# A decoder block with 8 experts on one core: expert tiles of 256 rows instead of 128, with the hidden layer computed already turned

## The chip, the cores and the metric

The kernel runs on one core of one Trainium2 chip. The metric is the device time of one execution in microseconds (us), here the median of three timed executions. In what follows PE is TensorE (PEld its weight loads), ACT is ScalarE, DVE is VectorE, POOL is GpSimd and SP is SyncE, which issues most of the DMAs.

## What is computed

Three residual layers on 4096 rows of 256 numbers (16 sequences of 256): a retention layer, cross attention over a context, and a feed-forward layer in which each row goes to 2 of 8 experts. Only the last is touched by the change:

```
logits = router(t)                       # t = layernorm(x), 4096 x 256
idx    = the 2 largest of 8; w = softmax over these two
eh = silu(t @ ew1[e] + eb1[e])           # 256 -> 512
eo = eh @ ew2[e] + eb2[e]                # 512 -> 256
y  = t + sum over the two experts of w * eo
```

For the inputs used here (seed 0) the experts get 651, 882, 2228, 1181, 354, 919, 873 and 1104 rows, 8192 in all. Cut into tiles that belong to one expert each, that is 68 tiles of 128 rows or 36 tiles of 256 rows.

## The kernel before

The first phase loops over the 16 sequences: retention, cross attention and router. For each row POOL scatters a copy, with the row's number, weights and experts beside it, into a slot array in HBM (`slot_in`, line 1766), in which each expert has a region of its own. When all rows are there, DVE computes a table `tab` for `FT` tiles (lines 1344 to 1370): expert, first slot row, and how many earlier tiles' scatters must have landed before a tile may add to the output. `FT` is fixed when the program is built: 72, the most that could be needed, rounded up to a multiple of four. Tiles past the real ones read a padding block and add to padding rows behind the output; the table makes each of those wait for every tile before it. A padding block is also written behind each expert's last row, by DMAs from SP and ACT (line 506, line 1667).

Every product is done in float32 at PE's faster reading of it, with each operand split in two: a high part (a rounded copy, made on ACT) and a low part (the operand less its high part, made on DVE). Three products stand for one: high x high, high x low, low x high (`PAIRS`). For the experts' weights both parts are made ahead of the second phase, in `high_weights` on ACT and `low_weights` on DVE (line 1202), 16 blocks of 128x1024; the last three of DVE's stand behind the table, at the end of the first phase.

The second phase takes tiles of 128 slot rows, one after the other, on two slots of every buffer. The engines each run a loop of their own, four tiles a pass, and wait for each other by semaphores. For tile i, PE turns the rows (`turn_rows`, line 879), multiplies them by the first layer with the rows as the stationary operand and 512 weight columns as the moving one (`hidden`, 6 products), turns the result back (`turn_hidden`, line 898, 4 turns) and multiplies by the second layer (`output`, 12 products of 256 columns). DVE adds the first bias (`add_hidden`, hsum), makes low parts (`low_rows`, `low_hidden`), adds the second bias (`add_out`, ysum), picks each row's weight and number (`pick_weight`, `number`). ACT makes high parts (`high_rows`, `high_hidden`), applies Silu (hid) and multiplies by the routing weight (`weigh`, yo). POOL adds the 128 finished rows to the output by an indirect DMA (`add_tile`, line 1806), and counts up `freed`, which lets DVE and ACT write the buffers yi and yo again. In a step, PE works on the turned rows of tile i+1, hidden of i, turned hidden of i-1 and output of i-2:

```
turn_rows(i + 1, half + slot, 1 - slot)
hidden(i, experts[k], slot)
turn_hidden(i - 1, 1 - slot)
output(i - 2, experts[k - 2] if k > 1 else expert(i - 2), slot)
```

An engine that needs the tile's expert as an address loads it from `tab` into a register (`expert(i)`), an instruction in its own queue.

Of the kernel before, what the change touches and what calls it, by code (L numbers as in the profile page):

```python
# [5 lines left out]
P = 128  # L6
# [32 lines left out]
CAP = B * T + P  # L39
FT = (TOPK * B * T + E * (P - 1)) // P  # L40
FT += -FT % 4
CONSTS = 18
EARLY = 5
ROWS = E * CAP + P
# [21 lines left out]
def build(nc, x, ctxT, maskrow, maskcol, wqkT, wvT, wgT, wpT, decay, wsT, bsk, bsv, wtT, bt, woT, bo,  # L66
# [11 lines left out]
    with ctx:  # L78
# [11 lines left out]
        pad = sb("pad", [P, ROW])  # L90
# [147 lines left out]
        w12 = s2("w12", [P, E, 2, 2, KD * H], f32r)  # L238
        bias = s2("bias", [P, E * (H + D)])
        xt = s2("xt", [P, 2, ROW])  # L240
        xT = s2("xT", [P, 2, 2, KD * P], f32r)
        hid = s2("hid", [P, 2, H])
        hsum = s2("hsum", [P, 2, H])
        ysum = s2("ysum", [P, 2, D])
        hT = s2("hT", [P, 2, 2, KH * P], f32r)
        yo = s2("yo", [P, 4, D])
        w_part = s2("w_part", [P, 2, TOPK])
        w_tile = s2("w_tile", [P, FT])
        id_tile = s2("id_tile", [P, FT])
        yi = s2("yi", [P, 4], u32)  # L250
# [74 lines left out]
        hT_f = sem("hT_f")  # L325
# [8 lines left out]
        hsum_s = sem("hsum_s")  # L334
# [60 lines left out]

        def hold(eng):

            eng.sem_inc(held, 1)
# [19 lines left out]
        def _(sp):  # L418
# [6 lines left out]
            def load_x(b):  # L425
# [15 lines left out]
                      (iota_t[:], iota_t_in), (parity[:], parity_in), (lowrow[:], lowrow_in)]  # L441
# [44 lines left out]
            for e in range(EARLY):  # L486
                weights(e)
            store_x2(B - 2)
            sp.wait_ge(xa_used, B)
            sp.wait_ge(*x_read(B - 1, X_Y))  # L490
            weights(5)
            sp.wait_ge(x_filled, x_item(B - 1, X_V1))
            weights(6)
            sp.wait_ge(x_filled, x_item(B - 1, X_S[1][3]))
            weights(7)
            sp.dma_start(out[B * T:B * T + P, :], pad[:, 0:D]).then_inc(padded, 16)
            sp.dma_start(slot_in[E * CAP:ROWS, :], pad[:]).then_inc(padded, 16)
            sp.wait_ge(x_filled, x_item(B - 1, X_O))
            sp.dma_start(bias[:, 0:E * H], eb1.partition_broadcast(P)).then_inc(bias_in, 16)
            sp.dma_start(bias[:, E * H:], eb2.partition_broadcast(P)).then_inc(bias_in, 16)  # L500
# [3 lines left out]
            for e in range(0, E, 2):  # L504
                at = sp.value_load(run_i[0:1, e:e + 1], min_val=e * CAP, max_val=e * CAP + B * T)
                sp.dma_start(slot_in[bass.ds(at, P), :], pad[:]).then_inc(padded, 16)
# [5 lines left out]
            def load_tile(i, slot):  # L512
                at = sp.value_load(tab[0:1, 1, bass.ds(i, 1)], min_val=0, max_val=ROWS - P)
                sp.dma_start(xt[:, slot, :], slot_in[bass.ds(at, P), :]).then_inc(xt_in[slot], 16)
# [3 lines left out]
            for i in range(2, 4):  # L518
                sp.wait_ge(xT_f, done(i - 2))
                sp.wait_ge(picked, i - 1)  # L520
                load_tile(i, i % 2)
            with sp.Fori(2, FT // 2) as h:
                for slot in range(2):
                    i = 2 * h + slot
# [4 lines left out]
                    load_tile(i, slot)  # L529
# [3 lines left out]
        def _(pe):  # L533
# [341 lines left out]
            def turn_rows(i, half, slot):  # L875
                pe.wait_ge(xt_in[slot], 16 * (half + 1))
                pe.wait_ge(xT_lo, done(i - 2))
                for k in range(KD):
                    last = nc.tensor.transpose(psum[:, slot, k * P:(k + 1) * P], xt[:, slot, k * P:(k + 1) * P],  # L879
                                               ident[:])  # L880
# [12 lines left out]

            def turn_hidden(i, slot):
                pe.wait_ge(sil_s, done(i))
                pe.wait_ge(hT_lo, done(i - 2))
                for k in range(KH):
                    last = nc.tensor.transpose(psum[:, 4 + slot, k * P:(k + 1) * P], hid[:, slot, k * P:(k + 1) * P],  # L898
                                               ident[:])
                last.then_inc(hT_f, 1)  # L900

            def output(i, e, slot):
                pe.wait_ge(hT_lo, done(i))
                pe.wait_ge(ysum_s, done(i - 2))
                o = psum[:, 6 + slot, 0:D]
                for k in range(KH):
                    for n, (a, w) in enumerate(PAIRS):
                        last = mm(o, hT[:, slot, a, k * P:(k + 1) * P],
                           w12[:, bass.ds(e, 1), 1, w, k * D:(k + 1) * D].rearrange("p a f -> p (a f)"),
                           k == 0 and n == 0, k == KH - 1 and n == 2)  # L910
                last.then_inc(l2_f, 1)

            experts = {}
# [4 lines left out]
            def step(i, half, k, rows=True, out=True, turned=True):  # L918
                slot = k % 2
                if rows:  # L920
                    turn_rows(i + 1, half + slot, 1 - slot)
                if k == 0:
                    experts[k] = expert(i)
                hidden(i, experts[k], slot)
                if turned:
                    turn_hidden(i - 1, 1 - slot)
                if out:
                    output(i - 2, experts[k - 2] if k > 1 else expert(i - 2), slot)
                if k < 3:
                    experts[k + 1] = expert(i + 1)  # L930

            pe.sem_inc(xT_f, 2)
            pe.sem_inc(l1_f, 2)
            pe.sem_inc(hT_f, 2)
# [3 lines left out]
            pe.wait_ge(lo_w, 2 * E)  # L938
            step(0, 0, 0, out=False, turned=False)
            step(1, 0, 1, out=False)  # L940
            step(2, 1, 2)
            step(3, 1, 3)
            with pe.Fori(1, FT // 4 - 1) as turn:
                for k in range(4):
                    step(4 * turn + k, 2 * turn + k // 2, k)
            for k in range(3):
                step(FT - 4 + k, FT // 2 - 2 + k // 2, k)
            step(FT - 1, FT // 2 - 1, 3, rows=False)
            turn_hidden(FT - 1, 1)
            output(FT - 2, expert(FT - 2), 0)  # L950
            output(FT - 1, expert(FT - 1), 1)
# [3 lines left out]
        def _(dve):  # L955
# [241 lines left out]
            def low_weights(first, end):  # L1197

                for n in range(first, end):
                    dve.wait_ge(hi_w, n + 1)  # L1200
                    w = w12[:, n // 2, n % 2]
# [140 lines left out]
            for count in (xT_lo, hT_lo, hsum_s, ysum_s):  # L1342
                dve.sem_inc(count, 2)
# [568 lines left out]
```

## Time and profile before

| | |
|---|---|
| median of 3 timed executions | 1139.1 us (1135.9 to 1140.89) |
| profiled execution, in all | 1142.49 us |
| its span | 1140.7 us |
| its mean granted clock | 0.952 |
| busy: PE / PEld / DVE / ACT / POOL | 88% / 75% / 76% / 51% / 31% |

The span runs from the first to the last instruction of the profiled execution. Busy shares are means over all stages. The second phase begins near 852 us; what stands there is read by stretches of time.

### The profile page before, as it was taken

Reading aid. Unit: us, or ns where it says so; the run is one execution under the profiler, and the core shown is the slowest. Engines: PE = TensorE matmul, PEld = TensorE weight load, DVE = VectorE, ACT = ScalarE, POOL = GpSimd, SP = SyncE. Lnnn points to the kernel's source line nnn. Section 1 sums busy time; section 2 is a strip of 40 time slices with the busy share of each in tenths; the row PEclk is TensorE's granted clock in tenths of the full one; section 3 lists DMA queues with packets and bytes.
Section 4 is the critical chain, followed back from the end, with each engine's and each line's share of the span. In section 5 each row is a group of like instructions: output and inputs, shape, how many; then the busy total and the mean of one; then the engine's idle time right before and its main releaser. Section 6 shows DMA issues by size and latency. Waiting matters only on the chain.

```text
span 1140.7 us, 29045 instructions
## 1 busy us (share of the span) xinstructions
PE 1002.5 (88%) x8336; PEld 850.6 (75%) x8337; DVE 863.8 (76%) x2288; ACT 586.3 (51%) x1416; POOL 352.8 (31%) x317
## 2 busy tenths in 40 slices
PE   5589999999999999999999999997529999999993
PEld 4478777877777777777778777786417888888882
DVE  5666878778787887877878778785776777777771
ACT  3234546455464654646446464464804555555551
POOL 2021241432314333243332433313111444444442
PEclk8688999999999999999999999998858999999997
DMA  6100101101011010110101101016432444444442
GB/s 199 65 34 1 43 20 41 60 19 41 19 41 60 19 41 19 41 60 19 41 19 41 58 20 41 19 34 258 149 130 46 75 72 73 74 74 74 74 70 28
DMA packets 45678, 66.02 MB, mean 58 GB/s; under 512 B 7104, under 2 KB 37840, under 8 KB 45264
## 3 DMA queue, kind: packets, MB, share of 16 engines
q1 hardware_dynamic: 31632, 47.13, 12.8%
q0 software_dynamic: 13440, 17.97, 9.5%
q10 hardware_dynamic: 576, 0.53, 0.1%
q8 instruction: 17, 0.28, 0.1%
q14 instruction: 13, 0.11, 0.0%
HBM read 42.13 MB, written 23.48 MB: 58 GB/s over the span
## 4 chain that ended last, share of the span: by engine, by line
PE 61%; DVE 22%; issue 8%; ACT 3%; DMA 3%; POOL 2%; DVEq 1%; SPq 0%; POOLq 0%; ACTq 0%
PE psum L535 54%; DVE xn L971 3%; PE psum L898 3%; DVE R L1019 3%; DVE pT L1089 2%; DVE stats L962 2%; DMA out<-yo,yi 2%; PE psum L879 2%; PE psum L552 2%; POOL rstd L1733 1%; DVE rot_a L995 1%; DVE xc L1126 1%; DVE xb L1043 1%; DVE oh L1165 1%; DVE gate L1025 1%
## 5 line engine op out<-in xcount | busy, mean ns | idle before, releaser
L1806 POOL DMA_INDIRECT out<-yo,yi x72 | 111.5, 1549 | 176.0 <-DVE yi L1418 87.1
L1536 ACT ACTIVATE pr<-psum,nmx 128x256 f32<-128x256 f32 x256 | 117.8, 486 | 49.6 <-DVE nmx L1077 49.6
L535 PE MATMUL psum<-w,xT 128*128 x432 | 121.1, 416 | 0.7 <-issue 0.6
L1766 POOL DMA_INDIRECT slot_in<-xn,posu x64 | 67.9, 1061 | 171.7 <-DVE posu L1195 157.1
L535 PE MATMUL psum<-w,hT 128*128 x864 | 120.1, 288 | 0.3 <-DVE ysum L1412 0.2
L535 PEld LDWEIGHTS psum<-w,hT 128*128 128x128 f32 x864 | 106.8, 189 | 1.1 <-issue 0.9
L535 PEld LDWEIGHTS psum<-w,xT 128*128 128x128 f32 x432 | 77.8, 192 | 17.7 <-issue 2.8
L1743 POOL TENSOR_TENSOR ctx_l<-ctx_raw,ctx_h 128x1024 fp32r<-128x1024 f32 x16 | 38.0, 2375 | 160.7 <-ACT ctx_h L1522 160.7
L1077 DVE TENSOR_REDUCE nmx<-psum 128x2 f32<-128x512 f32 x128 | 79.5, 685 | 8.6 <-PE psum L535 7.3
L1019 DVE TENSOR_TENSOR R<-psum,DM 128x384 f32<-128x384 f32 x128 | 64.0, 552 | 23.7 <-PE psum L535 23.7
L1731 POOL TENSOR_SCALAR veps<-mv 128x2 f32<-128x2 f32 x48 | 10.5, 218 | 212.5 <-DVE mv L966 204.4
L708 PE MATMUL psum<-ident,pr 128*128 128x128 f32 x512 | 71.8, 285 | 1.3 <-ACT pr L1536 1.3
L535 PE MATMUL psum<-qT,kT 32*128 32x256 f32 (+1 forms) x768 | 46.6, 295 | 22.5 <-DVE R L1019 16.8
L535 PEld LDWEIGHTS psum<-qT,kT 32*128 32x128 f32 x768 | 39.8, 197 | 35.5 <-DVE R L1019 25.5
L1695 ACT ACTIVATE yo<-ysum,w_tile 128x256 f32<-128x256 f32 x72 | 36.7, 510 | 52.7 <-DVE ysum L1412 28.0
L708 PEld LDWEIGHTS psum<-ident,pr 128*128 128x128 f32 x512 | 57.9, 145 | 7.0 <-issue 2.6
L535 PE MATMUL psum<-w_p,gate 128*128 128x256 f32 x256 | 59.8, 388 | 0.4 <-DVE gate L1036 0.4
L1412 DVE TENSOR_TENSOR ysum<-psum,bias 128x256 f32<-128x256 f32 x72 | 30.6, 425 | 36.3 <-issue 31.4
L1689 ACT ACTIVATE hT<-psum 128x512 fp32r<-128x512 f32 x72 | 42.5, 591 | 29.6 <-PE psum L898 29.2
L552 PE MATMUL psum<-ident,xn 128*128 128x128 f32 x192 | 32.4, 294 | 28.3 <-DVE xn L971 28.3
L535 PE MATMUL psum<-w_vc,xnT 128*128 128x512 f32 x192 | 54.6, 421 | 2.8 <-DVE w_vc L1260 2.8
L1406 DVE TENSOR_TENSOR hsum<-psum,bias 128x512 f32<-128x512 f32 x72 | 49.8, 692 | 8.9 <-PE psum L535 3.7
(205 smaller groups left out, 2617.9 us busy)
## 6 DMA issues: line engine op xcount, KB each, us to landing
xt<-slot_in SPq DMA_DIRECT2D x72, 130.0 KB
ctx_raw<-in_ctxT SPq DMA_DIRECT2D x16, 512.0 KB, 3.3
w<-in_ew SPq DMA_DIRECT2D x16, 512.0 KB, 7.0
xa<-in_x SPq DMA_DIRECT2D x16, 256.0 KB, 3.8
out<-xc SPq DMA_DIRECT2D x16, 256.0 KB, 2.2
mrow<-in_maskrow SPq DMA_DIRECT2D x16, 128.0 KB, 3.7
bias<-in_eb SPq DMA_DIRECT2D x1, 2048.0 KB, 7.1
out<-yo,yi POOLq DMA_INDIRECT x72
```

Of the source, the lines that this page charges most:

```text
L535: return nc.tensor.matmul(o, l, r, start=first, stop=last)
L552: last = nc.tensor.transpose(bank[:, c * T + t * P:c * T + (t + 1) * P], src[:, t, c * P:(c + 1) * P], ident[:])
L708: last = nc.tensor.transpose(xbank(n)[:, (s * KD + g) * P:(s * KD + g + 1) * P], pr[:, g * HPG + r, s * P:(s + 1) * P], ident[:])
L1019: V.tensor_tensor(R[:, h, :], rbank(R_S[h])[:, 0:SC], DM[:, h, :], ALU.mult).then_inc(r_by_dve, 1)
L1077: V.tensor_reduce(nmx[:, t, r::HPG], xbank(n).rearrange("p (g s) -> p g s", g=KD), AX.X, ALU.max, negate=True).then_inc(nmx_s, 1)
L1406: V.tensor_tensor(hsum[:, slot, :], psum[:, 2 + slot, :], bias[:, bass.ds(e * H, H)], ALU.add).then_inc(hsum_s, 1)
L1536: ins = A.activation(pr[:, h, :], xbank(n)[:, g * T:(g + 1) * T], ACT.Exp, bias=nmx[:, t, h:h + 1], accum_out=rsum[:, t, h:h + 1])
L1689: A.activation(hT[:, slot, 0, :], psum[:, 4 + slot, :], ACT.Copy).then_inc(hT_hi, 1)
L1695: A.activation(yo[:, place, :], ysum[:, place % 2, :], ACT.Copy, scale=w_tile[:, bass.ds(i, 1)]).then_inc(y_s, 1)
L1743: G.tensor_tensor(ctx_l[:].rearrange("p c s -> p (c s)"), ctx_raw[:].rearrange("p c s -> p (c s)"), ctx_h[:].rearrange("p c s -> p (c s)") ...
L1766: G.indirect_dma_start(slot_in[:, :], bass.IndirectOffsetOnAxis(ap=posu[:, t, k:k + 1], axis=0), xn3[:, t, :], None).then_inc(scattered, 16)
L1806: G.indirect_dma_start(out[:, :], bass.IndirectOffsetOnAxis(ap=yi[:, k:k + 1], axis=0), yo[:, k, :], None, compute_op=ALU.add).then_inc(ad ...
```

## The change

A tile has `TR` = 256 rows (`RH` = 2 halves of 128) and there are `FT` = 39 tiles, no longer rounded up. Everything that moves rows moves 256: the load of a tile, the padding blocks, the two scatters per tile in `add_tile`.

The hidden layer is computed already turned: the weights are the stationary operand, four chunks of 128 hidden units, and the 256 turned rows the moving one, in 24 products of 256 columns. A hidden unit is then a partition, so its bias is one number per partition and goes into the Silu instruction; `add_hidden`, `turn_hidden` and the broadcast bias buffer are gone. Silu reads PSUM directly, in four pieces of 128x256, two after each half of `hidden`. `high_hidden` and `low_hidden` read its result, 128x1024, from SBUF.

The first layers no longer lie in SBUF as two parts, but as they came (`w1`). For each tile ACT makes a high part of the tile's expert (`w_high`) and DVE the low part (`w_low`), into the two-slot buffer `w1t`. Only the second layers are split ahead of time, 8 blocks instead of 16.

In a step PE now does the turned rows of i+1, hidden of i and output of i-1.

```diff
-FT = (TOPK * B * T + E * (P - 1)) // P
-FT += -FT % 4
+FT = (TOPK * B * T + E * (TR - 1)) // TR
...
-            def hidden(i, e, slot):
+            def hidden(i, slot):
                 pe.wait_ge(xT_lo, done(i))
-                pe.wait_ge(hsum_s, done(i - 2))
-                o = psum[:, 2 + slot, :]
-                for k in range(KD):
-                    for n, (a, w) in enumerate(PAIRS):
-                        last = mm(o, xT[:, slot, a, k * P:(k + 1) * P],
-                           w12[:, bass.ds(e, 1), 0, w, k * H:(k + 1) * H].rearrange("p a f -> p (a f)"),
-                           k == 0 and n == 0, k == KD - 1 and n == 2)
-                last.then_inc(l1_f, 1)
+                pe.wait_ge(w1_lo, i + 1)
+                pe.wait_ge(sil_s, half_done(i - 2, 1))
+                for c in range(KH):
+                    o = psum[:, 2 + 2 * slot + c // 2, (c % 2) * TR:(c % 2 + 1) * TR]
+                    for k in range(KD):
+                        for n, (w, a) in enumerate(PAIRS):
+                            last = mm(o, w1t[:, slot, w, k * H + c * P:k * H + (c + 1) * P],
+                                      xT[:, slot, a, k * TR:(k + 1) * TR], k == 0 and n == 0, k == KD - 1 and n == 2)
+                    if c % 2:
+                        last.then_inc(l1_f, 1)
...
+            def w_low(i, e, slot):
+                dve.wait_ge(w1_hi, i + 1)
+                V.tensor_tensor(w1t[:, slot, 1, :], w1[:, bass.ds(e, 1), :].rearrange("p a f -> p (a f)"),
+                                w1t[:, slot, 0, :].bitcast(f32), ALU.subtract).then_inc(w1_lo, 1)
...
-            low_weights(13, 2 * E)
             dve.drain().then_inc(phase1, 1)
...
+            def w_high(i, e, slot):
+                act.wait_ge(l1_f, half_done(i - 2, 1))
+                A.activation(w1t[:, slot, 0, :], w1[:, bass.ds(e, 1), :].rearrange("p a f -> p (a f)"), ACT.Copy
+                             ).then_inc(w1_hi, 1)
+
+            def silu(i, e, slot, n):
+                act.wait_ge(l1_f, half_done(i, n))
+                act.wait_ge(hT_lo, done(i - 2))
+                for c in range(2 * n, 2 * n + 2):
+                    ins = A.activation(hid[:, slot, c * TR:(c + 1) * TR],
+                                       psum[:, 2 + 2 * slot + n, (c % 2) * TR:(c % 2 + 1) * TR], ACT.Silu,
+                                       bias=b_1[:, bass.ds(e * KH + c, 1)])
+                ins.then_inc(sil_s, 1)
...
                     high_rows(i + 1, 1 - slot)
+                    weigh(i - 2, place(k - 2))
+                    silu(i, e, slot, 0)
+                    w_high(i + 1, later, 1 - slot)
+                    silu(i, e, slot, 1)
+                    high_hidden(i, slot)
```

Where the change puts instructions, at two places. First ACT, one step inside the loop of the second phase, before. The name on the left of an arrow is what is written; REGISTER_ALU, TENSOR_LOAD and ISA rows compute addresses and waits.

```order
L1679 ACTIVATE xT<-psum 128x256
L1693 REGISTER_ALU
L1695 ISA
L1695 ACTIVATE yo<-ysum,w_tile 128x256
L1689 ACTIVATE hT<-psum 128x512
L1684 ACTIVATE hid<-hsum 128x512
```

And the same step on ACT in the changed kernel:

```order
L1673 ACTIVATE xT<-psum 128x512
L1699 ISA
L1699 ACTIVATE yo<-ysum,w_tile 128x256
L1699 ISA
L1699 ACTIVATE yo<-ysum,w_tile 128x256
L1681 ISA
L1684 ISA
L1684 ACTIVATE hid<-psum,b 128x256
L1684 ISA
L1684 ACTIVATE hid<-psum,b 128x256
...
L1677 ACTIVATE w1t<-w 128x1024
...
L1692 ACTIVATE hT<-hid 128x1024
```

Four instructions a tile have become nine; the copy of the first layer stands between the two halves of Silu, and the high part of the hidden rows, which stood ahead of Silu and belonged to the tile before, now stands behind it and belongs to the same tile.

Second DVE, one step inside the loop before (k = 1 of a pass), from the first operation on a tile to the last:

```order
L1412 TENSOR_TENSOR ysum<-psum,bias 128x256
L1377 REGISTER_ALU
L1378 TENSOR_TENSOR xT<-psum,xT 128x256
...
L1406 TENSOR_TENSOR hsum<-psum,bias 128x512
L1401 REGISTER_ALU
L1401 TENSOR_LOAD tab
L1401 ISA x2
L1418 REGISTER_ALU
L1418 COPY yi<-id_tile 128x1
L1383 TENSOR_TENSOR hT<-psum,hT 128x512
```

And in the changed kernel:

```order
L1402 TENSOR_TENSOR ysum<-psum,b 128x512
...
L1410 COPY yi<-id_tile 128x2
L1382 ISA
L1382 TENSOR_TENSOR w1t<-w,w1t 128x1024
L1397 ISA
L1397 TENSOR_LOAD tab
L1397 ISA x3
L1397 TENSOR_LOAD tab
L1397 ISA x2
L1376 REGISTER_ALU
L1377 TENSOR_TENSOR hT<-hid,hT 128x1024
```

The sum with the bias (hsum) is gone, the low part of the first layer stands in its place but behind yi, and the loads of two experts stand between it and the low part of the hidden rows.

## Rows read from the trace of the kernel before

**Rows 1.** The page, part 1: busy time and share of the span.
```profile
PE 1002.5 (88%) x8336; PEld 850.6 (75%) x8337; DVE 863.8 (76%) x2288; ACT 586.3 (51%) x1416; POOL 352.8 (31%) x317
```

**Rows 2.** Busy time by stretch: bounds, length, each engine, clock, DMA share, GB/s.
```profile
1000.00:1040.00 40.00, 39.82 (x268) 35.21 (x267) 30.89 (x100) 21.77 (x45) 17.10 (x12) 1.00 0.46 73
```

**Rows 3.** The chain that ended last: start, length, what; output products four passes apart.
```profile
903.65 1.42 PE psum L535 x12
...
961.22 1.42 PE psum L535 x12
```

**Rows 4.** Timeline of PE's weight loads, one tile: start, length, engine, line, operation.
```profile
1013.43 1.23 PEld L535 LDWEIGHTS psum<-w,xT 128*128 128x128 f32 x6
1014.70 0.58 PEld L898 LDWEIGHTS psum<-ident,hid 128*128 128x128 f32 x4
1015.26 1.48 PEld L535 LDWEIGHTS psum<-w,hT 128*128 128x128 f32 x12
1016.68 0.24 PEld L879 LDWEIGHTS psum<-ident,xt 128*128 128x128 f32 x2
1016.89 1.23 PEld L535 LDWEIGHTS psum<-w,xT 128*128 128x128 f32 x6
```

**Rows 5.** Timeline of DVE in one pass of four tiles.
```profile
1001.80 0.69 DVE L1383 TENSOR_TENSOR hT<-psum,hT 128x512 fp32r<-128x512 f32 x1 [0.17 <-ACT hT L1689]
1003.85 0.43 DVE L1412 TENSOR_TENSOR ysum<-psum,bias 128x256 f32<-128x256 f32 x1 [1.36 <-issue]
...
1005.38 0.69 DVE L1406 TENSOR_TENSOR hsum<-psum,bias 128x512 f32<-128x512 f32 x1
...
1012.90 0.68 DVE L1383 TENSOR_TENSOR hT<-psum,hT 128x512 fp32r<-128x512 f32 x1
1013.65 0.42 DVE L1412 TENSOR_TENSOR ysum<-psum,bias 128x256 f32<-128x256 f32 x1
```

**Rows 6.** Timeline of ACT beside them.
```profile
1004.55 0.51 ACT L1695 ACTIVATE yo<-ysum,w_tile 128x256 f32<-128x256 f32 x1 [1.28 <-DVE ysum L1412]
1004.96 0.58 ACT L1689 ACTIVATE hT<-psum 128x512 fp32r<-128x512 f32 x1
1006.18 0.63 ACT L1684 ACTIVATE hid<-hsum 128x512 f32<-128x512 f32 x1 [0.64 <-DVE hsum L1406]
```

**Rows 7.** Timeline near the phases' border: shapes like the new ones.
```profile
789.15 1.05 ACT L1579 ACTIVATE w<-w 128x1024 fp32r<-128x1024 f32 x1
...
817.05 9.58 ACT L1579 ACTIVATE w<-w 128x1024 fp32r<-128x1024 f32 x10
...
828.54 5.76 DVE L1202 TENSOR_TENSOR w<-w 128x1024 fp32r<-128x1024 f32 x5
...
833.64 0.47 ACT L1564 ACTIVATE r1th<-psum,b_r1h 128x256 f32<-128x256 f32 x1 [3.94 <-PE psum L535]
834.01 0.47 ACT L1566 ACTIVATE r<-psum,b_r 128x256 f32<-128x256 f32 x1
835.85 1.22 DVE L1202 TENSOR_TENSOR w<-w 128x1024 fp32r<-128x1024 f32 x1
```

**Rows 8.** Phase border: SP's wait (total, times, longest), a stretch, first product.
```profile
SPq L510 <- DVEq L1372: 1.9, 1, 1.9
840.00:860.00 20.00, 4.24 (x10) 2.40 (x10) 12.84 (x45) 2.05 (x3) 4.45 (x4) 0.50 0.31 100
856.70 2.92 PE L535 MATMUL psum<-w,xT 128*128 x6 [0.44 <-issue]
```

**Rows 9.** The end: PE's last products, then the chain's last pieces.
```profile
1117.84 3.63 PE L535 MATMUL psum<-w,hT 128*128 x24 [0.21 <-DVE ysum L1412]
1128.65 3.57 DMA out<-yo,yi
1133.01 1.55 POOL out L1806
```

**Rows 10.** POOL: one scatter behind another.
```profile
818.65 0.96 POOL L1766 DMA_INDIRECT slot_in<-xn,posu  x1 [0.30 <-issue]
```

More of the change, by code:

```diff
@@ L1420, in step @@
[L1420 to L1435 removed]
+                hold(dve)
@@ L1448, in _ @@
-            for k in range(3):
-                step(FT - 4 + k, FT // 2 - 2 + k // 2, k)
-            step(FT - 1, FT // 2 - 1, 3, rows=False)
-            add_out(FT - 3, expert(FT - 3), 1)
-            low_hidden(FT - 1, 1)
-            for i in range(FT - 3, FT):
-                if i > FT - 3:
-                    add_out(i, expert(i), i % 2)
+            for i in range(3):
+                if i > 1:
+                    add_out(i - 2, expert(i - 2), i % 2)
+                low_rows(i + 1, (i + 1) % 2)
+                pick_weight(i + 1, (i + 1) // 2, (i + 1) % 2)
+                if i > 1:
+                    number(i - 2, i - 2)
+                w_low(i + 1, expert(i + 1), (i + 1) % 2)
+                low_hidden(i, i % 2)
@@ new lines, in _ @@
+            with dve.Fori(1, (FT - 3) // 4) as turn:
+                later = None
+                for k in range(4):
+                    i, slot = 4 * turn - 1 + k, (k + 1) % 2
+                    earlier, e = later if k else (expert(i - 2), expert(i + 1))
+                    add_out(i - 2, earlier, slot)
+                    low_rows(i + 1, 1 - slot)
+                    pick_weight(i + 1, 2 * turn + k // 2, 1 - slot)
+                    number(i - 2, place(k - 2))
+                    w_low(i + 1, e, 1 - slot)
+                    if k < 3:
+                        later = expert(i - 1), expert(i + 2)
+                    low_hidden(i, slot)
@@ new lines, in _ @@
+            for i in range(FT - 4, FT):
+                add_out(i - 2, expert(i - 2), i % 2)
+                if i < FT - 1:
+                    low_rows(i + 1, (i + 1) % 2)
+                    pick_weight(i + 1, (i + 1) // 2, (i + 1) % 2)
+                number(i - 2, (i - 2) % 4)
+                if i < FT - 1:
+                    w_low(i + 1, expert(i + 1), (i + 1) % 2)
+                low_hidden(i, i % 2)
+            for i in range(FT - 2, FT):
+                add_out(i, expert(i), i % 2)
@@ L1720, in _, with expert @@
-            for i in range(FT - 3, FT):
+                for h in range(RH):
+                    ins = A.activation(yo[:, n, h, :], ysum[:, n % 2, h, :], ACT.Copy,
+                                       scale=w_tile[:, bass.ds(RH * i + h, 1)])
+                ins.then_inc(y_s, 1)
+            def expert(i):
+                return act.value_load(tab[0:1, 0, bass.ds(i, 1)], min_val=0, max_val=E - 1)
+            act.wait_ge(w1_in, 2 * 16)
+            e = expert(0)
+            w_high(0, e, 0)
@@ new lines, in _ @@
+            high_rows(0, 0)
+            for i in range(3):
+                high_rows(i + 1, (i + 1) % 2)
+                if i > 1:
+                    weigh(i - 2, i - 2)
+                later = expert(i + 1)
+                w_high(i + 1, later, (i + 1) % 2)
+                silu(i, e, i % 2, 0)
+                silu(i, e, i % 2, 1)
+                high_hidden(i, i % 2)
+                e = later
+            with act.Fori(1, (FT - 3) // 4) as turn:
+                later = None
+                for k in range(4):
+                    i, slot = 4 * turn - 1 + k, (k + 1) % 2
+                    e = later if k else expert(i)
+                    later = expert(i + 1)
+                    high_rows(i + 1, 1 - slot)
+                    weigh(i - 2, place(k - 2))
[3 more added lines that the diff above has]
+                    high_hidden(i, slot)
@@ L1721, in _ @@
+            for i in range(FT - 4, FT):
+                e = expert(i)
+                if i < FT - 1:
+                    high_rows(i + 1, (i + 1) % 2)
+                weigh(i - 2, (i - 2) % 4)
+                silu(i, e, i % 2, 0)
+                if i < FT - 1:
+                    w_high(i + 1, expert(i + 1), (i + 1) % 2)
+                silu(i, e, i % 2, 1)
+                high_hidden(i, i % 2)
+            for i in range(FT - 2, FT):
                 weigh(i, i % 4)
```

315 lines of the change are left out of this document (128 added, 187 removed).

## The prediction

> **What bounds the kernel now.** I read the page first, then the stretches of the expert phase, then single engines, then the two ends of that phase. [Rows 1] show TensorE busy for 88% of the span, and [rows 2] show one stretch of the expert phase: 39.8 of 40 us busy on PE, 30.9 on DVE, 21.8 on ACT, granted clock 1.00. So TensorE sets the pace there. Its weight loads [rows 4] give the cost of each step of a 128-row tile, from one start to the next: hidden 1.27 (1013.43 to 14.70), turning the hidden rows 0.56, output 1.42, turning the next rows 0.21, in sum 3.46 us. The chain [rows 3] gives the pace with the loop's own cost in it: the same output product stands at 903.65 and at 961.22, four passes of four tiles later, so 14.39 us a pass, of which 4 x 3.46 = 13.84 are products and 0.55 is the end of a pass. 72 tiles cost 72 x 3.46 + 16 x 0.55 = 258 us; with a slow start that is the stretch from 856.7 [rows 8] to about 1121.5 [rows 9].
>
> Two ends lie around it. Before it [rows 8] SP waits for the scattered rows (L509), then 1.9 us more for DVE's end of the first phase (L510), then for the tile. Behind it the four padding tiles write the same rows, so each scatter waits for the one before: 1128.65 to 1133.01 is 4.36 us a tile [rows 9], and from the last issue to the end of the span are 1140.7 - 1133.0 = 7.7 us. From PE's end to the end of the span that makes 19.2 us.
>
> **The change, part by part (expert phase).** *TensorE.* A 256-row tile has 24 hidden and 24 output products of 256 columns and four row turns; the eight turns of hidden rows per 256 rows are gone. An output product costs 1.42 / 12 = 0.118 us, and the new hidden products have its shape (0.118 against 1.27 / 12 = 0.106 for half of a 512-column one). With the four turns at the 0.56 of the hidden ones: 2.84 + 2.84 + 0.56 = 6.24 us a tile, against 6.92 for two old tiles. But 39 tiles of 256 are 8% more rows than 72 of 128: 39 x 6.24 + 8 x 0.55 = 248 us. If TensorE stayed the bound, that is 10 us less.
>
> *Does it stay the bound?* First the sums. Two old tiles keep DVE busy for 30.9 / 40 x 6.92 = 5.35 us [rows 2]; two hsum and two hT (2 x 0.69 + 2 x 0.68, [rows 5]) go, w_low and low_hidden (2 x 1.22, [rows 7]) come: at most 5.05. ACT has 21.8 / 40 x 6.92 = 3.77; two hT and two hid (2 x 0.58 + 2 x 0.63, [rows 6]) go, four Silu pieces of 0.37 and two 128x1024 copies of 0.96 [rows 7] come: 4.75. Neither reaches 6.24. But they wait for each other in a ring, and the ring has no slack of a tile in it. On ACT `weigh(i-2)` stands ahead of both Silu halves of tile i. It needs `add_out(i-2)`, which on DVE stands behind `low_hidden(i-1)`; that needs `high_hidden(i-1)`, the last thing ACT did for tile i-1, behind `w_high(i)` and both Silu halves. So the loops advance one tile per round of the ring:
> - low_hidden to the start of add_out: five 128x1024 subtractions of this kind took 5.76 [rows 7], one is busy 1.22; pitch 1.14 with nothing behind it, 1.22 + 0.07 with the gap of 1012.90 to 1013.65 [rows 5]; I take 1.20.
> - add_out of 128x512: 0.69 busy (hsum's row), then the handover to ACT: 0.27 from ysum to yo, 0.11 from hsum to hid [rows 5, 6]; I take 0.18. Sum 0.87.
> - weigh, two pieces: 0.41 from one to the next [rows 6]; 0.82.
> - Silu half: two 128x256 pieces from PSUM with a bias per partition. Nearest are the two rows at 833.64 and 834.01 [rows 7]: 0.37 pitch, 0.47 busy. 0.74.
> - w_high, 128x1024: ten took 9.58 [rows 7], 0.95.
> - Second Silu half 0.74, and 0.15 since high_hidden waits until its last write is there.
> - high_hidden: 1.05 [rows 7] and 0.03 to DVE. 1.08.
> Sum 6.53 us, so 0.3 over TensorE's 6.24. At the end of a pass DVE also has its branch and two loads between low_hidden and add_out: 1.36 idle there against 0.07 in the other steps [rows 5], so 1.3 a pass, and it lies in the ring: (4 x 6.53 + 1.3) / 4 = 6.86 us a tile. Bounds: 6.24 + 0.14 = 6.38 if every doubtful piece is at its low end (TensorE then paces), 7.3 if all are at their high end.
>
> The Trainium skill has a figure for the splitting of Silu. ScalarE: Activation LUTs, What ACT_TABLE_LOAD costs, gives 280 ns + 0.833 ns per element for an ACTIVATE with a per-partition bias and 93 ns of overlap back to back; that is 0.40 us a piece, an estimate of 0.12 us more a tile than by my rows, 4 to 5 us in all. The yo rows (0.51 busy, 0.41 pitch) agree with it, the rows at 833.64 lie below it.
>
> *Start.* The three low weights behind the tables go, so L510's 1.9 us can go. Against that the eight padding blocks and the first tile are twice as long, four row turns instead of two run at the granted clock of 0.50 [rows 8], and the 512-wide copies take 0.2 and 0.3 longer. First part of W1 is cut on ACT and DVE while the tile is on its way. I take the first hidden product at 856.7 as before, bounds -2 and +3. It runs at half speed: six products of 512 took 2.92 there against 1.27, so for twice the columns about 3.3 longer; before, only the same kind of loss was shared with a wait for tile 2. I add 3. The other weights that are no longer cut ahead of time were cut while DVE and ACT waited for the last block's products; nothing for them.
>
> *Middle.* 38 steps from hidden(0) to hidden(38): 38 x 6.53 + 8 x 1.3 = 258.5. From hidden(38) to the last product: 2.84, Silu 0.74 + 0.15, 1.08 and 1.20, then output 2.84: 8.9 in sum. With the slow start PE ends at 856.7 + 3 + 258.5 + 8.9 = 1127.1.
>
> *Tail.* Three padding tiles instead of four (36 of 39 are real, 68 of 72 before), each with two scatters: 4.36 + 1.55 + 0.30 between issues [rows 9, 10] = 6.21 a tile. The last output is 3.2 behind the one before, and from it to POOL are 0.87 + 0.92 + 0.2 = 2.0, so the last pair starts 2.0 - 3.2 + 6.2 = 5.0 behind PE's end; then 1.85 to its second issue and 7.7 to the end: 14.6, against 19.2 before.
>
> **Sum.** 1127.1 + 14.6 = 1141.7 against a span of 1140.7: +1.0 us. PE's end comes 5.6 later, the tail is 4.6 shorter. The profiled execution took 1142.49 in all, 1.8 over its span, and the three timed runs have a median of 1139.1, so I set the sum's difference on the median: 1140.
>
> **Rivals.**
> 1. *TensorE paces (faster).* If the ring is below 6.24, each tile costs 6.24 and a pass 0.55: 38 x 0.29 + 8 x 0.75 = 17 us less, 1123. It decides as soon as the ring loses 0.3 us: a Silu pitch of 0.33, a handover of 0.1 and a low_hidden pitch of 1.14 together do it. For it: each engine's own sum is a fifth below 6.24, and before the change a similar order left PE full [rows 2]. Against it: the ring is made of rows of the same shapes, and most of it (1.22, 0.95, 1.05) is firm.
> 2. *The ring is longer (slower).* Four Silu pieces at yo's pitch 0.41 (+0.16), the handover at 0.27 (+0.09), two waits on its own writes instead of one on ACT (+0.15), low_hidden at 1.29 (+0.09): 7.0 us, 38 x 0.45 = 17 us more, 1157. By the Trainium skill's figure above alone it would be a quarter of that, 1145; the chance below is for both.
> 3. *The scatters pace.* A pair takes 3.4 to issue and with its landing 6.2 of the 6.86, and each expert's first tile waits for the landing before it. If a pair lands 1.4 later (4.96 instead of 3.57 was seen once in the chain), 7.6 at each padding tile adds 3 to 5 us at the tail; the seven changes of expert inside are covered by the two tiles of slack that `freed` leaves. 1145.
> 4. *The start is worse by the longer pads, rows and first tile*: +3, 1143.
>
> **How the numbers follow.** Timing can tell about 0.5% (5.7 us) from no change. Forecast (ring at 6.7 to 7.0, 1133 to 1147): 0.42, of which 0.30 within 0.5%, 0.06 on each side. Rival 1: 0.26, all faster. Rival 2: 0.20, slower. Rival 3: 0.08, of which 0.05 slower and 0.03 the same. Rival 4: 0.04, half of it the same, half slower. Faster 0.32, same 0.35, slower 0.33. The range from 1120 to 1158 holds rival 1's 1123 and rival 2's 1157 and leaves a tenth on each side.
>
> **What would show it.** In the profile after: pass to pass of the output product 27.4 us (25.5 if TensorE paces, 28 and more in rival 2); PE idle 0.3 to 0.6 us ahead of each tile's first hidden product, released by DVE's w1t; ACT idle 1 to 1.5 us ahead of the first yo of a tile, released by ysum; first product near 857; PE's end near 1127; 14 to 15 us behind it. I am wrong if ACT has no such idle time, if hidden products of 256 columns take other than 0.118, or if low_hidden with both sources in SBUF is not 1.22.

## The result, and the profile after

The changed kernel took 1134.5 us (median of 20 executions, 1132.9 to 1137.6), the one before 1137.6 us in 20 executions run beside it (1134.8 to 1141.7). The ratio is 0.9971 with a 95% interval of 0.9963 to 0.9979, so 0.3% or 3 us faster. I had forecast 1140, 0.9 us more than before. The time lies inside the range, but the change has a sign that its measurement makes out, and mine was the other one.

The profiled execution took 1135.39 us, its span 1133.6, its mean granted clock 0.955. The page's first part, which answers to [rows 1]:

```profile
PE 986.8 (87%) x8636; PEld 857.2 (76%) x8637; DVE 819.3 (72%) x1983; ACT 625.4 (55%) x1472; POOL 365.1 (32%) x323
```

PE's busy time fell by 15.7 us of 1002.5, the span by 7.1. The same stretch of the second phase as in [rows 2] shows why not all of it came through (bounds, length, busy time of PE, PEld, DVE, ACT, POOL with counts, clock, DMA share, GB/s):

```profile
1000.00:1040.00 40.00, 38.58 (x320) 37.05 (x318) 25.89 (x55) 29.18 (x54) 18.42 (x13) 1.00 0.49 79
```

PE is no longer full: 38.6 of 40 us where it had 39.8, with DVE at 25.9 and ACT at 29.2. No engine is full. Starts say more than busy times here. PE's timeline (start, length, engine, line, operation, idle time ahead of it and its releaser), `hidden` in the first two tiles and in one full pass with one `turn_rows` (L890), then the last `hidden` and the last `output`:

```profile
857.96 4.71 PE L545 MATMUL psum<-xT,w1t 128*128 128x256 f32 x24
862.87 2.97 PE L545 MATMUL psum<-xT,w1t 128*128 128x256 f32 x24
...
988.09 3.09 PE L545 MATMUL psum<-xT,w1t 128*128 128x256 f32 x24 [0.96 <-DVE w1t L1382]
994.48 3.08 PE L545 MATMUL psum<-xT,w1t 128*128 128x256 f32 x24
...
1000.23 0.60 PE L890 MATMUL psum<-ident,xt 128*128 128x128 f32 x4
1000.87 3.09 PE L545 MATMUL psum<-xT,w1t 128*128 128x256 f32 x24
1007.26 2.99 PE L545 MATMUL psum<-xT,w1t 128*128 128x256 f32 x24
1014.56 3.08 PE L545 MATMUL psum<-xT,w1t 128*128 128x256 f32 x24 [1.05 <-DVE w1t L1382]
...
1105.43 2.96 PE L545 MATMUL psum<-xT,w1t 128*128 128x256 f32 x24 [0.40 <-issue]
...
1112.53 3.13 PE L545 MATMUL psum<-w,hT 128*128 x24 [1.31 <-DVE hT L1377]
```

A step inside a pass takes 6.39 us three times, the one at its end 7.30, so a pass takes 26.47. PE then waits about 1 us for DVE's `w1t`. There are seven such long steps: the first pass begins behind a step of 6.54. PE's end is 1115.66 (1112.53 and 3.13).

The ring in DVE's timeline (it answers to [rows 5]), one ordinary step, and then the end of a pass:

```profile
995.86 0.68 DVE L1402 TENSOR_TENSOR ysum<-psum,b 128x512 f32<-128x512 f32 x1
...
999.40 1.22 DVE L1382 TENSOR_TENSOR w1t<-w,w1t 128x1024 fp32r<-128x1024 f32 x1 [1.45 <-ACT w1t L1677]
1001.10 1.23 DVE L1377 TENSOR_TENSOR hT<-hid,hT 128x1024 fp32r<-128x1024 f32 x1 [0.48 <-ACT hT L1692]
1002.25 0.68 DVE L1402 TENSOR_TENSOR ysum<-psum,b 128x512 f32<-128x512 f32 x1
...
1007.50 1.23 DVE L1377 TENSOR_TENSOR hT<-hid,hT 128x1024 fp32r<-128x1024 f32 x1 [0.49 <-ACT hT L1692]
1009.54 0.69 DVE L1402 TENSOR_TENSOR ysum<-psum,b 128x512 f32<-128x512 f32 x1 [0.81 <-issue]
```

And in ACT's (it answers to [rows 6]), the same step:

```profile
996.67 0.91 ACT L1699 ACTIVATE yo<-ysum,w_tile 128x256 f32<-128x256 f32 x2 [1.51 <-DVE ysum L1402]
997.49 0.81 ACT L1684 ACTIVATE hid<-psum,b 128x256 f32<-128x256 f32 x2
998.20 1.05 ACT L1677 ACTIVATE w1t<-w 128x1024 fp32r x1
999.15 0.83 ACT L1684 ACTIVATE hid<-psum,b 128x256 f32<-128x256 f32 x2
1000.01 1.06 ACT L1692 ACTIVATE hT<-hid 128x1024 fp32r<-128x1024 f32 x1
```

Read together they are the round of the prediction, start to start: ysum 995.86 → yo 996.67 (0.81) → Silu 997.49 (0.82) → w1t 998.20 (0.71) → Silu 999.15 (0.95) → ACT's hT 1000.01 (0.86) → DVE's hT 1001.10 (1.09) → the next ysum 1002.25 (1.15). The sum is 6.39, which is the step. At a pass end the last piece is 2.04 instead of 1.15.

The waits between 900 and 1080 us (who waited for what: total, times, longest) say that this holds for all tiles:

```profile
DVE w1t L1382 <- ACT w1t L1677: 41.5, 28, 1.6
ACT yo L1699 <- DVE ysum L1402: 41.0, 27, 1.6
...
PE psum L545 <- DVE w1t L1382: 7.0, 7, 1.1
```

ACT waits 1.5 us for DVE in each of 27 tiles and DVE 1.5 us for ACT in each of 28. For PE the list has seven waits, the pass ends. In the other steps PE's wait is too short for the list, but the starts show it: `hidden` begins 0.64 us behind `turn_rows` (1000.23 to 1000.87), and 0.35 in run e1 below, where nothing holds it.

The border of the phases answers to [rows 8]; the chain that ended last (start, length, what):

```profile
846.49 5.37 DMA slot_in<-pad
...
853.82 3.09 DMA xt<-slot_in
...
858.07 2.83 PE psum L545 x12
```

DVE's end of the first phase is gone from the chain, and the padding blocks, which now take 5.37 us, stand in its place: the first product is at 857.96 against 856.70. The end answers to [rows 9, 10], POOL's timeline:

```profile
1105.30 1.55 POOL L1829 DMA_INDIRECT out<-yo,yi  x1 [0.30 <-issue]
1109.76 1.55 POOL L1829 DMA_INDIRECT out<-yo,yi  x1 [2.92 <-DMA out<-yo,yi]
1111.62 2.19 POOL L1829 DMA_INDIRECT out<-yo,yi  x1 [0.30 <-issue]
1117.51 1.55 POOL L1829 DMA_INDIRECT out<-yo,yi  x1 [3.71 <-ACT yo L1699]
...
1123.75 1.55 POOL L1829 DMA_INDIRECT out<-yo,yi  x1 [2.84 <-DMA out<-yo,yi]
1125.60 1.55 POOL L1829 DMA_INDIRECT out<-yo,yi  x1 [0.30 <-issue]
```

The last pair begins 8.1 us behind PE's end, and 8.0 us after its second issue the span ends.

| us | before | before, profiled again | after | forecast |
|---|---|---|---|---|
| first hidden product | 856.70 | 857.73 | 857.96 | 856.7 |
| from it to PE's end | 264.8 | 262.1 | 257.7 | 270.4 |
| from PE's end to the span's | 19.2 | 17.9 | 17.9 | 14.6 |
| span | 1140.7 | 1137.7 | 1133.6 | 1141.7 |

The second column is the run below; beside it, the profile of before that the prediction rests on is 3 us longer. Its execution (1142.49) lies 4.9 over the median of the 20.

### The profile page after: what moved, and what is told of

Its sections match the earlier page's. It is cut to its first block, busy times and chain, and to the rows that moved or that the text cites. A ratio compares the mean times of both kernels' runs of the same rounds, so it can differ in the third digit from the quotient of the medians.

```text
span 1133.6 us, 27327 instructions
## 1 busy us (share of the span) xinstructions
PE 986.8 (87%) x8636; PEld 857.2 (76%) x8637; DVE 819.3 (72%) x1983; ACT 625.4 (55%) x1472; POOL 365.1 (32%) x323
## 4 chain that ended last, share of the span: by engine, by line
PE 41%; DVE 24%; ACT 14%; issue 12%; DVEq 2%; DMA 2%; POOL 2%; ACTq 1%; SPq 0%; POOLq 0%
PE psum L545 39%; ACT hid L1684 4%; ACT hT L1692 3%; ACT w1t L1677 3%; DVE xn L967 3%; DVE R L1015 2%; DVE ysum L1402 2%; DVE pT L1085 2%; DVE stats L958 2%; PE psum L562 1%; POOL rstd L1755 1%; DVE rot_a L991 1%; DVE xc L1122 1%; DVE xb L1039 1%; DVE oh L1161 1%
## 5 line engine op out<-in xcount | busy, mean ns | idle before, releaser
L1829 POOL DMA_INDIRECT out<-yo,yi x78 | 124.3, 1594 | 156.1 <-DMA out<-yo,yi 74.0
L545 PE MATMUL psum<-xT,w1t 128*128 128x256 f32 x936 | 121.3, 285 | 9.7 <-DVE w1t L1382 7.3
L545 PEld LDWEIGHTS psum<-xT,w1t 128*128 128x128 f32 x936 | 113.7, 190 | 17.8 <-issue 8.8
L545 PE MATMUL psum<-w,hT 128*128 x936 | 115.6, 280 | 1.8 <-DVE hT L1377 1.8
L545 PEld LDWEIGHTS psum<-w,hT 128*128 128x128 f32 x936 | 111.7, 188 | 2.2 <-issue 2.2
L1382 DVE TENSOR_TENSOR w1t<-w,w1t 128x1024 fp32r<-128x1024 f32 x39 | 47.8, 1227 | 57.2 <-ACT w1t L1677 56.6
L1377 DVE TENSOR_TENSOR hT<-hid,hT 128x1024 fp32r<-128x1024 f32 x39 | 47.8, 1225 | 24.7 <-ACT hT L1692 24.7
L1684 ACT ACTIVATE hid<-psum,b 128x256 f32<-128x256 f32 x156 | 63.9, 465 | 0.0
L1530 ACT ACTIVATION_READ_ACCUMULATOR pr<-psum,nmx 128x1 f32 x256 | 56.0, 219 | 0.0
```

The costliest lines, as they stand in the source:

```text
L545: return nc.tensor.matmul(o, l, r, start=first, stop=last)
L1377: V.tensor_tensor(hT[:, slot, 1, :], hid[:, slot, :], hT[:, slot, 0, :].bitcast(f32), ALU.subtract).then_inc(hT_lo, 1)
L1382: V.tensor_tensor(w1t[:, slot, 1, :], w1[:, bass.ds(e, 1), :].rearrange("p a f -> p (a f)"), w1t[:, slot, 0, :].bitcast(f32), ALU.subtract ...
L1530: ins = A.activation(pr[:, h, :], xbank(n)[:, g * T:(g + 1) * T], ACT.Exp, bias=nmx[:, t, h:h + 1], accum_out=rsum[:, t, h:h + 1])
L1684: ins = A.activation(hid[:, slot, c * TR:(c + 1) * TR], psum[:, 2 + 2 * slot + n, (c % 2) * TR:(c % 2 + 1) * TR], ACT.Silu, bias=b_1[:, ba ...
L1829: G.indirect_dma_start(out[:, :], bass.IndirectOffsetOnAxis(ap=yi[:, n, h:h + 1], axis=0), yo[:, n, h, :], None, compute_op=ALU.add).then_ ...
```

## The experiments

Each time is a median, each ratio is to the kernel before on the same chip with its 95% interval. "Kernel after" is the changed one. Differences to the kernel after are between medians of different series, and the kernel before itself had 1137.6, 1140.2, 1138.6 and 1138.2 us in the four of them. So such a difference is good to 2 or 3 us: by the ratios e1 gains 22 us on the kernel after and not 19.5, and e2 loses 13 and not 16.4. The steps in the traces, which repeat to 0.02 us, carry the argument. Diffs are in the second phase's loops.

**The kernel before once more**, without an edit.

> The kernel before, unchanged, for a second profile. The profiled execution of before took 1142.49 us, 4.9 above the median of 20 runs. If that is chance of one execution, this profile's span is near 1136, and the stretches that are longer in the first one show where the 4 us lay: in the first phase (sixteen sequences) if it is the clock at the start, in the second if it is the scatters.

One execution gave 1139.6 us and a span of 1137.7. PE's timeline at the start, in the first profile and then in this one:

```profile
861.57 0.69 PE L879 MATMUL psum<-ident,xt 128*128 128x128 f32 x2 [1.94 <-DMA xt<-slot_in]
```

```profile
857.73 2.92 PE L535 MATMUL psum<-w,xT 128*128 x6 [0.44 <-issue]
860.54 0.69 PE L879 MATMUL psum<-ident,xt 128*128 128x128 f32 x2
```

In the first profile PE waited 1.94 us for tile 2's rows. Here it doesn't wait, and the tail is 1.35 shorter. Neither came a second time, so of the 7.1 us between the two first spans I put 3 down to that execution and 4.1 to the change; medians say 3.0.

**Cut the ring: weigh behind the Silu halves (e1).** One line on ACT:

```diff
                     high_rows(i + 1, 1 - slot)
-                    weigh(i - 2, place(k - 2))
                     silu(i, e, slot, 0)
                     w_high(i + 1, later, 1 - slot)
                     silu(i, e, slot, 1)
                     high_hidden(i, slot)
+                    weigh(i - 2, place(k - 2))
```

> In the loop of the second phase weigh(i-2) on ACT is moved from ahead of both Silu halves to behind high_hidden(i); nothing else. Ring theory (ACT and DVE wait for each other once a tile, 6.39 us a step): the ring is cut, weigh and add_out are no longer ahead of Silu, so TensorE paces with 6.24 to 6.3 us a tile and 0.55 a pass: a pass takes 25.5 instead of 26.5, eight passes give 7 to 8 us, 1127. Rival (TensorE's own work and its waits for tiles set the pace, the idle time of ACT costs nothing): no change, 1134 to 1136.

Measured: 1115.0 us (1112.6 to 1117.3), ratio 0.978 [0.976, 0.980], 19.5 us under the kernel after. First the stretch of 1000 to 1040 us, then its chain:

```profile
1000.00:1040.00 40.00, 40.00 (x348) 40.00 (x348) 28.70 (x62) 33.19 (x60) 22.68 (x14) 1.00 0.50 82
```

```profile
993.03 5.57 PE psum L545 x48
998.60 0.44 PE psum L890 x4
999.04 5.57 PE psum L545 x48
```

Its timeline has `turn_rows` and `hidden` 0.35 us apart:

```profile
992.43 0.60 PE L890 MATMUL psum<-ident,xt 128*128 128x128 f32 x4
...
992.78 3.08 PE L545 MATMUL psum<-xT,w1t 128*128 128x256 f32 x24
```

PE is full and a tile takes 6.01 us, at pass ends too. So what held the kernel after above PE's own 6.01 hung on the place of `weigh`; e2, e3 and e6 below test that it is the ring. The gain is far above the expected one, because both my figures for PE alone were too high: 48 products take 5.57 (0.116 each) and four turns 0.44, not 2.84 + 2.84 + 0.56, and no 0.55 a pass is to be seen. The three steps ahead of the loop take 17.6 us in both kernels. In the 35 behind them, 35 x 0.38 + 7 x 0.91 = 19.7 by the steps, against 19.5 measured.

**An extra copy in the ring (e2), beside it (e3).** A copy of 128x512 to an unused buffer on ACT, once per tile, behind `weigh` or ahead of it. It adds work and leaves nothing out. (`spare` is a new buffer, declared beside the others.)

```diff
                     weigh(i - 2, place(k - 2))
+                    A.activation(spare[:], pad[:].rearrange("p h d -> p (h d)")[:, 0:512], ACT.Copy)
                     silu(i, e, slot, 0)
```

```diff
                     high_rows(i + 1, 1 - slot)
+                    A.activation(spare[:], pad[:].rearrange("p h d -> p (h d)")[:, 0:512], ACT.Copy)
                     weigh(i - 2, place(k - 2))
```

> One more copy of 128x512 (0.50 us from start to start) on ACT in each of the 32 tiles inside the loop, between weigh and the first Silu half. Ring theory: it lengthens each step by its full 0.5, 32 x 0.5 = 16 us, 1150. Rival (TensorE paces, ACT is idle for 1.5 us a tile): 1 to 4 us at most.

> The same copy, as often, but ahead of weigh, where ACT waits 1.5 us for ysum. Ring theory: it lies in that wait and costs nothing, 1134 to 1136. Rival (it is ACT's sum of work that sets the pace): as much as in the run with the copy inside the ring.

Measured: e2 1150.9 us, ratio 1.0089 [1.0064, 1.0114], 16.4 over the kernel after. e3 1135.4 us, ratio 0.9965 [0.9942, 0.9989], no different from it. ACT's timeline in e2, and then in e3:

```profile
1005.41 0.91 ACT L1700 ACTIVATE yo<-ysum,w_tile 128x256 f32<-128x256 f32 x2 [1.50 <-DVE ysum L1403]
1006.22 0.62 ACT L1729 ACTIVATE spare<-pad 128x512 f32<-128x512 f32 x1
1006.75 0.81 ACT L1685 ACTIVATE hid<-psum,b 128x256 f32<-128x256 f32 x2
```

```profile
1004.97 0.63 ACT L1728 ACTIVATE spare<-pad 128x512 f32<-128x512 f32 x1
1006.62 0.91 ACT L1700 ACTIVATE yo<-ysum,w_tile 128x256 f32<-128x256 f32 x2 [1.02 <-DVE ysum L1403]
```

The same 0.53 us (1006.22 to 1006.75) costs 0.52 a tile in the one place (a step of 6.91 instead of 6.39) and nothing in the other (there the step stays 6.39 to 6.40), where it only shortens ACT's wait from 1.5 to 1.0. ACT's sum of work isn't the bound; its stretch from yo to hT lies in the chain that is.

**The extra copy with the ring cut (e6)**: e1's order with the copy in e2's place.

```diff
                     high_rows(i + 1, 1 - slot)
-                    weigh(i - 2, place(k - 2))
+                    A.activation(spare[:], pad[:].rearrange("p h d -> p (h d)")[:, 0:512], ACT.Copy)
                     silu(i, e, slot, 0)
...
                     high_hidden(i, slot)
+                    weigh(i - 2, place(k - 2))
```

> weigh behind high_hidden, as in the run of 1115.0 us, and in it the additional copy of 128x512 ahead of the first Silu half, which cost 16 us in the changed kernel's order. Ring theory: with the ring cut, TensorE's 6.01 us a tile paces and ACT has 0.9 us a tile to spare: 0 to 1 us more, 1115 to 1116. Rival (ACT's work as such paces in both): 10 us and more, 1125 to 1131.

Measured: 1115.2 us, ratio 0.9806 [0.9788, 0.9825], 0.2 over e1 by the medians, and its steps are e1's 6.01. What cost 0.52 us a step in the ring is free once the ring has slack.

**No padding tiles (e4, e5).** `FT` set to what these inputs need, after the change 36 and before it 68. Such a kernel fits only inputs with as few tiles; it leaves no row out here. In e4 the code behind the loops is fitted to the new count, which the diff leaves out.

```diff
-FT = (TOPK * B * T + E * (TR - 1)) // TR
+FT = 36
...
```

```diff
-FT = (TOPK * B * T + E * (P - 1)) // P
-FT += -FT % 4
+FT = 68
```

> The changed kernel with 36 tiles instead of 39, which is as many as these inputs fill: no padding tile is left, all else as changed. If the padding tiles cost what any tile costs and the chain of their scatters makes the end: 3 x 6.6 = 20 us in the middle, and the end behind TensorE's last product falls from 17.9 to about 12 (0.8 + 0.9 + 0.3 to the first scatter, 1.85 to the second, 8 to the end), 1109 in all. Rival (the end is set by the scatters' own landing, not by padding tiles waiting for each other): only the 20 us, 1115.

> The kernel before with 68 tiles instead of 72, as many as these inputs fill. 4 x 3.6 = 14.4 us in the middle and about 6 at the end: 1117. With the run of 36 tiles it shows what the larger tile does when neither kernel computes padding tiles: 36 x 256 rows against 68 x 128 are still 6% more rows. If the larger tile's gain is in the rows it computes, the two are 8 us apart; if it is only in the padding, they are equal.

Measured: e4 1109.7 us, ratio 0.9753 [0.9736, 0.9769], 24.8 under the kernel after. Expected were 1109 and, for the rival, 1115. e5 1114.6 us, ratio 0.9801 [0.9782, 0.982], 23 under the kernel before (its median of 1137.6), where 1117 were expected. One of POOL's last scatters in e4:

```profile
1091.03 2.39 POOL L1832 DMA_INDIRECT out<-yo,yi  x1 [0.30 <-issue]
```

PE's end moves from 1115.7 to 1095.2 and the tail from 17.9 to 12.7. So 3 padding tiles of 256 rows cost about as much as 4 of 128, and padding hides little of the change's gain: without any on either side it is 4.9 us, where the expectation had 8 or nothing.

**The ring in the kernel before (e7).** Does the 0.55 us at each of its pass ends come of the same order on ACT?

```diff
                     high_rows(i + 1, 1 - slot)
-                if out:
-                    weigh(i - 3, (k + 1) % 4)
                 if turned:
                     high_hidden(i - 1, 1 - slot)
                 silu(i, slot)
+                if out:
+                    weigh(i - 3, (k + 1) % 4)
```

> The kernel before with weigh(i-3) moved behind Silu in the loop, the same reordering as in the run of 1115.0 us. TensorE's products alone paced e1's loop with no cost at the end of a pass, while before each pass of four tiles costs 0.55 above its products. If that 0.55 comes from the ring of ACT and DVE, whose step is longest at the end of a pass: up to 16 x 0.55 = 9 us less, 1129. Rival (it is TensorE's own branch and register loads, or nothing that ACT's order touches): no change, 1136 to 1139.

Measured: 1141.2 us, ratio 1.0031 [1.0014, 1.0047], 0.3% slower. Between 990 and 1012 us its chain is PE's work but for 0.04 us, so the reordering took nothing off; why it made the kernel 0.3% slower isn't shown. Where the 0.55 lies is seen in PE's timeline of the kernel before, in the middle of a pass and around its end:

```profile
1002.39 0.38 PE L879 MATMUL psum<-ident,xt 128*128 128x128 f32 x2
1002.53 1.64 PE L535 MATMUL psum<-w,xT 128*128 x6
1004.00 0.60 PE L898 MATMUL psum<-ident,hid 128*128 128x128 f32 x4
...
1007.97 1.66 PE L535 MATMUL psum<-w,hT 128*128 x12
1009.64 0.41 PE L879 MATMUL psum<-ident,xt 128*128 128x128 f32 x2
1009.97 1.66 PE L535 MATMUL psum<-w,xT 128*128 x6
1011.47 0.60 PE L898 MATMUL psum<-ident,hid 128*128 128x128 f32 x4
```

The products aren't slower: from `hidden` to `turn_hidden` are 1.47 us in the middle and 1.50 at the end. What grows are gaps. From `output` to `turn_rows`, where PE's loop branches, are 1.67 us instead of 1.50 (1004.36 to 1005.86). From `turn_rows` to `hidden`, where the first step of a pass loads its expert into a register, are 0.33 instead of 0.14. One step earlier it is 0.27: that `hidden` begins at 1006.13, 0.06 behind the end of DVE's hsum [rows 5]. That makes 0.49 of the 0.55 in this pass. The branch and the load fit what e7's expectation named as the rival, but no run moves them.

**Ring cut and no padding (e8).** The edits of e1 and e4 together.

> weigh behind high_hidden, and 36 tiles, as many as these inputs fill. With the ring cut a padding tile costs TensorE's 6.0 us instead of the ring's 6.6: 3 x 6.0 = 18 in the middle and 5 at the end below the 1115.0 of the run with 39 tiles, 1092. Against the kernel before with 68 tiles (1114.6) that gives what tiles of 256 rows bring when neither the ring nor padding tiles stand in the way, 22 us. Rival (with 36 tiles something else, the scatters with their 6.2 us a pair at each change of expert, paces): 1097 or more.

Measured: 1092.3 us, ratio 0.959 [0.9573, 0.9608]. Expected were 1092, and 1097 or more if the scatters had paced. Against e5 that is 22 us (24 by the ratios): this is what tiles of 256 rows give when the ring is cut and neither kernel has padding tiles. With the ring left in, it was 4.9.

**One load out of the ring (e9).** On DVE at the head of each pass, the register load for `w_low`'s address behind `add_out`:

```diff
-                    earlier, e = later if k else (expert(i - 2), expert(i + 1))
+                    earlier, e = later if k else (expert(i - 2), None)
                     add_out(i - 2, earlier, slot)
+                    if not k:
+                        e = expert(i + 1)
```

> The changed kernel, but in the first tile of each pass DVE loads the next tile's expert into a register behind add_out instead of ahead of it; nothing else moves. At the end of a pass the ring waits for DVE's branch and two loads (0.9 us longer than in the other steps). Ring theory: each of the 8 passes loses one load of 0.3 us from the ring, 2 to 3 us, 1132. Rival (the branch alone, or the loads' latency, which runs beside low_hidden anyway): 0 to 1 us.

Measured: 1129.4 us, ratio 0.9922 [0.9905, 0.9938], 5 under the kernel after; expected were 2 to 3. DVE's timeline at a pass end:

```profile
1003.05 1.23 DVE L1377 TENSOR_TENSOR hT<-hid,hT 128x1024 fp32r<-128x1024 f32 x1 [0.49 <-ACT hT L1694]
1004.37 0.69 DVE L1402 TENSOR_TENSOR ysum<-psum,b 128x512 f32<-128x512 f32 x1
1005.34 0.69 DVE L1372 TENSOR_TENSOR xT<-psum,xT 128x512 fp32r<-128x512 f32 x1 [0.28 <-issue]
```

From hT to ysum are now 1.32 instead of 2.04 us, a pass takes 25.77 (PE's `hidden` at 983.63 and 1009.40) instead of 26.47. So one load of two was 0.7 us of the round, at seven pass ends: 4.9. In its new place, between ysum and xT, it takes 0.37 (0.97 from start to start instead of 0.60), but that piece isn't in the ring.

Of all these, e1 is the one to keep for any routing of the rows, since it has the full 39 tiles. With these inputs it takes 1115.0 us, 2.2% under the kernel before.

## Why the prediction was wrong, point by point

**Right: what bounds.** That TensorE would no longer set the pace, but a ring over DVE and ACT, is shown by e1, e2, e3 and e6. So are its members; their sum (6.39) is the step with nothing left over. The signs named for it are there: PE's wait for `w1t` (0.3 in an ordinary step, 0.96 to 1.05 at pass ends), ACT's 1.5 ahead of each yo. Forecast pass 27.4, measured 26.47.

**Wrong: the sum of the middle, 270.4 against 257.7.** The step that failed is "38 x 6.53 + 8 x 1.3" with "I add 3" ahead of it. Its terms:
- *The first step.* From hidden(0) to hidden(1) I charged a whole round and 3 us for the slow clock, 9.53. It took 4.91 (857.96 to 862.87). The first tiles have no finished tile behind them, so there is no `weigh`, no `add_out` and no `output` between the two; only the 24 products (4.71 us at a granted clock that starts at 0.50) and the turns stand there. That is 4.6 us, by far the largest error in a single step.
- *The round.* 6.39 against 6.53, 37 times: 5.2 us. (The terms listed for it add up to 6.55; the 6.53 is a slip of 0.02.) The pieces were each right within 0.06: handover and add_out 0.81 (0.87), low_hidden 1.15 (1.20), Silu halves 0.71 and 0.86 (0.74 and 0.89), the others within 0.01. All errors above 0.01 had one sign. The last four steps, behind the loop, are 6.23 to 6.30.
- *The pass end.* 0.91 seven times against 1.3 eight times: 4.0 us. The entry into the first pass cost 0.15 (6.54), not a full pass end. I added the idle time before ysum in [rows 5] to a longer operation. From the start of hT to the start of ysum were 2.05 us there (1001.80 to 1003.85) with an hT of 0.69, and are 2.04 now with one of 1.23: the branch and two loads run beside the operation. What carries over is start to start, not the idle time.
- *The last piece.* From hidden(38) to PE's end 10.2 against 8.9, 1.3 more: PE waits 1.31 for DVE's hT (the row at 1112.53). The three step terms make 13.8 of the 14.0 us by which the steps were shorter; less this 1.3 that is the 12.7.

**Wrong: the tail, 17.9 against 14.6.** The pair's pitch was right (1117.51 to 1123.75 is 6.24, forecast 6.21). I let tile 37's pair start when its rows were ready, 1.2 ahead of PE's end. But each padding tile waits for the one before, and tile 36's pair began only at 1109.76. That was 1.18 behind the end of its own yo (1107.67 and 0.91), as in most tiles (1.1 to 1.4), where I had allowed 0.2; the profile names the landing of tile 35's second scatter, which came at the same moment. With the ordinary 6.24 tile 37 would have begun at 1116.0: 1.6 of the 3.3 us. Tile 36's second scatter then took 2.19 on POOL instead of 1.55 and landed 5.1 behind its start instead of 3.6, so tile 37 began 7.75 later and not 6.24: 1.5 more. That is rival 3's late pair (it had 7.6), once, in the tail alone. The profile names yo as the releaser at 1117.51, but that tile's yo was finished at 1113.93; the landing is what fits. The last 0.3 lie behind the last issue, 8.0 for 7.7.

**Right by half: the start.** L510's wait went and the longer padding blocks took its place, 1.3 later than forecast and inside the bounds. The start moved by as much between executions of one kernel (856.70 and 857.73 before), so nothing hangs on it.

**The measure.** I took the difference to one profiled execution that was 3 us longer in its span than the second one. With the middle right and all else as forecast, the sum would have been 1129.0, 11.7 less than that profile. Of this the tail takes back 3.3, the start 1.3 and the long profile 3.0, which leaves 4.1 between the spans and 3.0 between the medians.

**The rivals.** Rival 1 wanted the ring under 6.24. It came to 6.39, but PE alone needs only 6.01 (e1), so the ring would have had to lose another 0.38 before PE paced: the point from which this rival decides lay lower than I put it. Its time, when the ring is cut, is e1's 1115.0, not 1123. I had read PE's steps from the starts of weight loads [rows 4], which gave the turns 0.56; the chain of before has 0.44 for four turns and 1.42 for twelve output products. And I had put 0.55 a pass on PE by analogy; e1 has nothing of it. Of rival 2 neither the 0.41 pitch for Silu nor the 0.27 handover came, and rival 4's start cost 1.3, not 3.

Of the Silu piece, the rows show a pitch of 0.36 reading PSUM (0.71 for two, 997.49 to 998.20) and 0.41 for yo reading SBUF (0.82 for two). The Trainium skill, Perfetto Trace Analysis, Optimizing Scalar/DVE Operations, gives ScalarE's data access as about 93 ns on SBUF and 51 on PSUM, 42 less. By that rule the 0.40 a piece, which the prediction worked out from the Trainium skill's ScalarE: Activation LUTs, would be an estimated 0.36 here, and the trace agrees.

## What to carry to other kernels

When a change shifts work between engines that wait for each other, add up one round of the chain through their in-order queues, start to start, and compare it with the busiest engine: here no engine was full, and moving one 0.8 us operation that need not stand in the round was worth about 20 us, more than six times the change itself. Count such a round only from the tile on which all its members exist, and check the pieces' starts, since idle time before an operation changes when the operation ahead of it grows. Before a forecast of a few tenths of a percent, see how far the profiled execution lies from the others.

## What the runs showed of the hardware

- Register loads and a branch in DVE's queue run beside the operation ahead of them: 2.04 us from start to start with an operation of 1.23, 2.05 with one of 0.69. With one load fewer it was 1.32, so that load cost 0.72 there; the same load between ysum and xT took 0.37.
- A product of 128x256 with its own weight load took 0.116 us for 48 in a row, whichever operand was the weight; six of 512 columns took 1.39 (0.232 each), as long as twelve of 256. So twice as many weight loads for the same columns cost nothing here, and computing the hidden layer turned costs PE nothing per column.
- In the kernel before, most of the 0.55 us that a pass end costs PE lies in gaps ahead of its products (in the pass shown 0.17 at the loop's branch, 0.19 at a register load, 0.13 at a `hidden` just behind hsum), not in the products, which take 1.47 to 1.50 to the next turn everywhere. Nothing of the kind is in e1. No run separates the three.
- In the kernel after, four of the 78 scatters took 2.19 to 2.48 us on POOL, all others 1.55 to 1.68; the one at 1111.62 landed 5.1 us behind its start, an ordinary one 3.6. The cause wasn't tried.
